# The start of a four-stage kernel: tokens' loads alone in the first block, weights' loads in the second, and the first normalisation by quarters

**Profiler page.** One profiled execution on the slowest core, in us unless ns is written; L12 is line 12 of the kernel. 1 busy time (PEld: TensorE's weight loads), 2 busy tenths in 40 slices (PEclk: granted clock), 3 DMA queues, 4 the chain that ended last, 5 costly groups with the idle time before them and its releaser, 6 DMA issues. The chain is left out here.

```text
span 1261.1 us, 22750 instructions
## 1 busy us (share of the span) xinstructions
PE 1138.9 (90%) x8114; PEld 952.0 (75%) x8114; DVE 779.9 (62%) x2361; ACT 617.8 (49%) x1207; POOL 426.6 (34%) x475
## 2 busy tenths in 40 slices
PE   4899999995799999993899999999999459999996
PEld 3677777774799999982688888788887349999996
DVE  3577777773265645444588788788777436566634
ACT  2577777772243535331556556555555024444542
POOL 1355555553141411105354354364243225111101
PEclk9699999999799999995899999999999659999999
DMA  3200000001210000001000000000000112000000
GB/s 81 66 1 0 0 0 0 0 1 34 59 43 1 2 1 1 1 1 50 1 2 26 1 1 26 1 1 1 1 1 1 34 42 60 2 9 1 10 1 17
DMA packets 23626, 18.37 MB, mean 15 GB/s; under 512 B 3400, under 2 KB 22384, under 8 KB 23536
## 3 DMA queue, kind: packets, MB, share of 16 engines
q1 hardware_dynamic: 23536, 17.19, 4.6%
HBM read 16.13 MB, written 1.05 MB: 14 GB/s over the span
## 5 line engine op out<-in xcount | busy, mean ns | idle before, releaser
L625 DVE SCALAR_TENSOR_TENSOR tokens_a<-ps,gates,tokens_a 128x128 f32<-128x128 f32 x512 | 144.2, 345 | 211.9 <-PE ps L521 209.0
L313 POOL TENSOR_TENSOR probs<-probs,rden 128x1024 f32<-128x1024 f32 x64 | 121.1, 1893 | 146.2 <-DVE rden L291 146.2
L418 POOL TENSOR_TENSOR norm<-norm,neg_half 128x4 f32<-128x4 f32 x36 | 36.6, 1016 | 361.5 <-DVE norm L414 361.5
L551 ACT ACTIVATE tokens_b<-ps,cols 128x512 f32<-128x512 f32 x128 | 81.0, 683 | 125.3 <-PE ps L513 125.3
L551 ACT ACTIVATE f_hidden<-ps,cols 128x512 f32<-128x512 f32 x128 | 80.9, 683 | 101.4 <-PE ps L513 101.4
L521 PEld LDWEIGHTS ps<-f_W,f_hidden 128*128 128x128 f32 x1024 | 124.1, 192 | 5.2
L521 PEld LDWEIGHTS ps<-e_W,tokens_b 128*128 128x128 f32 x1024 | 124.0, 192 | 5.0
L242 ACT ACTIVATE probs<-ps,nm 128x256 f32<-128x256 f32 x256 | 118.1, 481 | 13.3 <-DVE nm L285 13.3
L521 PE MATMUL ps<-e_W,tokens_b 128*128 128x128 f32 x1024 | 124.4, 275 | 0.0
L521 PE MATMUL ps<-f_W,f_hidden 128*128 128x128 f32 x1024 | 124.4, 275 | 0.0
L235 ACT COPY probsT<-ps 128x1024 f32<-128x1024 f32 x64 | 64.8, 1013 | 70.7 <-PE ps L207 70.6
(11 more groups left out here) (230 smaller groups left out, 2692.0 us busy)
## 6 DMA issues: line engine op xcount, KB each, us to landing
e_W<-in_L_ffn_w_dram SPq DMA_DIRECT2D x32, 128.0 KB, 2.3
f_W<-in_L_ffn_w_dram SPq DMA_DIRECT2D x32, 128.0 KB, 2.4
m_cw<-in_L_attn_conv_w_dram SPq DMA_DIRECT2D x4, 768.0 KB, 4.1
in_all<-in_L_attn_in_w_dram SPq DMA_DIRECT2D x1, 1288.0 KB, 7.0
x_all<-in_L_attn_X_dram SPq DMA_DIRECT2D x4, 256.0 KB, 3.7
out_dram<-x_all SPq DMA_DIRECT2D x4, 256.0 KB, 2.3
Wq<-in_L_attn_Wq_dram SPq DMA_DIRECT2D x1, 512.0 KB, 5.3
Wpost<-in_L_attn_Wpost_dram SPq DMA_DIRECT2D x4, 128.0 KB, 5.3
```

The source lines that it names most:

```text
L313: g.tensor_tensor(slot, slot, rden[:, j1 % 4, :].rearrange("p (w o) -> p w o", o=1).broadcast_to([P, W, 256]), ALU.mult).then_inc(s["n_rea ...
L551: last = a.activation(self.mem.hidden[:, k % 2, h, :], self.H[:, k % 2, h, :], self.func, bias=self.bias_of(n, h))
L625: last = v.scalar_tensor_tensor(out=acc[:, t, :], in0=self.Y[:, j % 2, t * P:(t + 1) * P], scalar=self.gates(of)[:, t, gate:gate + 1], in1 ...
```

**Timings so far.**

| what | value |
|---|---|
| time, median of 3 runs | 1261.98 us (1257.09 to 1262.55) |
| the profiled execution | 1262.82 us, span 1261.1 us |
| TensorE (PE) busy, whole span | 1138.9 us, 90% |
| VectorE (DVE) busy, whole span | 779.9 us, 62% |
| first 15 us of the span: PE busy, DVE busy | 0.07 us, 6.54 us |
| the 7 us from 15 to 22: PE busy | 7.00 us |

**Reference program.**

```python
def _layernorm(x, axis=-1, eps=1e-05):
    m = jnp.mean(x, axis=axis, keepdims=True)
    v = jnp.var(x, axis=axis, keepdims=True)
    return (x - m) / jnp.sqrt(v + eps)

# attention, on X = _layernorm(x)
Q = (X @ Wq).reshape(n, s, NUM_GROUPS, HEADS_PER_GROUP, KEY_WIDTH)
K = (X @ Wk).reshape(n, s, NUM_GROUPS, KEY_WIDTH)
V = (X @ Wv).reshape(n, s, NUM_GROUPS, VALUE_WIDTH)
...
x = L0_attn_X
x = x + _layernorm(_L0_attn_ref(_layernorm(x, axis=-1), L0_attn_Wq, L0_attn_Wk, L0_attn_Wv, L0_attn_Wpost), axis=-1)
```

**Modification.** The loads of the weights move from the first block into the second, where SyncE issues them while the other engines work. Wv gets a semaphore of its own, and the products with it wait for that one alone; the attention waits for the other seven loads as it begins. The first normalisation goes by quarters of four tiles: statistics of quarter 0, then of quarter g followed by the normalisation of quarter g - 1, with one power -1/2 for each quarter. The helper functions `layer_norm_stats` and `layer_norm_power` go away, since their bodies are now in place.

```diff
-    normalised_transposes(nc, mem, "a0", x_all, nT, mem.tokens_a, G * E, [w["Wv"][:]], w["attn_in"], w["attn_in_n"],
-                          to=mem.big_c, x_in=mem.x_in)
+    normalised_transposes(nc, mem, "a0", x_all, nT, mem.tokens_a, G * E, [w["Wv"][:]], w["values_in"], 16,
+                          to=mem.big_c, x_in=mem.x_in, more_loads=weight_loads)
...
+            pe.wait_ge(w["attn_in"], w["attn_in_n"])
             project(0, 0, 0)
...
-            layer_norm_stats(v, mem, name, lambda t: x_all[:, t, :], arrived)
-            for t in range(16):
-                v.wait_ge(rstd_ready, t // 8 + 1)
-                v.tensor_scalar(tokens[:, t, :], x_all[:, t, :], mem.mv[:, t, 0:1], mem.rstd[:, t:t + 1],
-                                ALU.subtract, ALU.mult).then_inc(n_ready, 1)
+            def statistics(g):
+                v.wait_ge(x_in[g], 16)
+                for t in range(4 * g, 4 * g + 4):
+                    v.bn_stats(mem.stats[:, t, :], x_all[:, t, :]).then_inc(bn, 1)
+                v.wait_ge(bn, 4 * g + 4)
+                for t in range(4 * g, 4 * g + 4):
+                    v.bn_aggr(mem.mv[:, t, :], mem.stats[:, t, :]).then_inc(merged, 1)
+                v.wait_ge(merged, 4 * g + 4)
+                v.tensor_scalar(mem.var[:, 4 * g:4 * g + 4], mem.mv[:, 4 * g:4 * g + 4, 1], EPS, None, ALU.add).then_inc(var_ready, 1)
+
+            def normalise(g):
+                v.wait_ge(rstd_ready, g + 1)
+                for t in range(4 * g, 4 * g + 4):
+                    v.tensor_scalar(tokens[:, t, :], x_all[:, t, :], mem.mv[:, t, 0:1], mem.rstd[:, t:t + 1],
+                                    ALU.subtract, ALU.mult).then_inc(n_ready, 1)
+
+            statistics(0)
+            for g in range(1, GROUPS):
+                statistics(g)
+                normalise(g - 1)
+            normalise(GROUPS - 1)
             v.wait_ge(n_ready, 16)
+
+        @block.sync
+        def _(sp):
+            more_loads(sp)
 
         @block.gpsimd
         def _(g):
-            layer_norm_power(g, mem, rstd_ready)
+            for q in range(GROUPS):
+                cols = slice(4 * q, 4 * q + 4)
+                g.wait_ge(var_ready, q + 1)
+                g.tensor_tensor(mem.rstd[:, cols], mem.var[:, cols], mem.neg_half[:, cols], ALU.pow).then_inc(rstd_ready, 1)
...
+        def weight_loads(sp):
+            sp.dma_start(w["Wv"][:], t["L0_attn_Wv"]).then_inc(w["values_in"], 16)
+            wk = t["L0_attn_Wk"].rearrange("d (g e) -> d g e", g=4)
+            for r in range(2):
+                sp.dma_start(w["Wkk"][:, :, r, :], wk).then_inc(w["attn_in"], 16)
+            sp.dma_start(w["Wq"][:], t["L0_attn_Wq"]).then_inc(w["attn_in"], 16)
+            wpost = t["L0_attn_Wpost"].rearrange("(g u c e) d -> u c e g d", g=4, u=2, c=2)
+            for u in range(2):
+                for c in range(2):
+                    sp.dma_start(w["Wpost"][64 * u:64 * u + 64, c::2, :], wpost[u, c]).then_inc(w["attn_in"], 16)
```

More of the change, by code:

```diff
@@ L66, in sem, with attention @@
         return self.sems[-1]
[L69 to L94, removed]
+def attention(nc, mem, x_all, w, weight_loads, later_loads):
     NB, TPB = 8, 2
@@ L315, in _, with normalised_transposes @@
             steps(g, emit, 3)
-def normalised_transposes(nc, mem, name, x_all, nT, tokens, width, products, weights_in, weights_n, to, x_in):
+def normalised_transposes(nc, mem, name, x_all, nT, tokens, width, products, weights_in, weights_n, to, x_in, more_loads):
     GROUPS = 4
     ps, ident = mem.ps, mem.ident
-    mem.var_ready = mem.sem(name + "_var_ready")
-    rstd_ready = mem.sem(name + "_rstd_ready")
+    bn, merged, var_ready, rstd_ready = (mem.sem(name + "_" + s) for s in ("bn", "merged", "var_ready", "rstd_ready"))
     n_ready, nT_mm, nT_sb, l_mm, copy_sb = (mem.sem(name + "_" + s) for s in ("n_ready", "nT_mm", "nT_sb", "l_mm", "copy_sb"))
@@ L340, in _ @@
         def _(v):
-            def arrived(t):
-                if t % 4 == 0:
-                    v.wait_ge(x_in[t // 4], 16)
-            layer_norm_stats(v, mem, name, lambda t: x_all[:, t, :], arrived)
-            for t in range(16):
-                v.wait_ge(rstd_ready, t // 8 + 1)
-                v.tensor_scalar(tokens[:, t, :], x_all[:, t, :], mem.mv[:, t, 0:1], mem.rstd[:, t:t + 1],
-                                ALU.subtract, ALU.mult).then_inc(n_ready, 1)
+            def statistics(g):
[17 more added lines that the diff above has]
+            normalise(GROUPS - 1)
             v.wait_ge(n_ready, 16)
+        @block.sync
+        def _(sp):
+            more_loads(sp)
         @block.gpsimd
         def _(g):
-            layer_norm_power(g, mem, rstd_ready)
+            for q in range(GROUPS):
+                cols = slice(4 * q, 4 * q + 4)
+                g.wait_ge(var_ready, q + 1)
+                g.tensor_tensor(mem.rstd[:, cols], mem.var[:, cols], mem.neg_half[:, cols], ALU.pow).then_inc(rstd_ready, 1)
         @block.tensor
@@ L1603, in program @@
         mem.x_in, mem.consts_ready = [mem.sem(f"x_in{g}") for g in range(4)], mem.sem("consts_ready")
-        w["attn_in"], w["attn_in_n"] = mem.sem("attn_in"), 8 * 16
+        w["attn_in"], w["attn_in_n"], w["values_in"] = mem.sem("attn_in"), 7 * 16, mem.sem("values_in")
         ident_zero = mem.sem("ident_zero")
@@ L1664, in _ @@
                     sp.dma_start(x_all[:, 4 * g:4 * g + 4, :], x[:, 4 * g:4 * g + 4, :]).then_inc(mem.x_in[g], 16)
[L1665 to L1673, removed]
             @block.vector
@@ L1692, in _ @@
                                 fill=1.0, base=0, channel_multiplier=1).then_inc(mem.consts_ready, 1)
-        attention(nc, mem, x_all, w, later_loads)
+        attention(nc, mem, x_all, w, weight_loads, later_loads)
         mem.end_phase()
```

**Predicted.** The prediction took the start's chain, TensorE waiting for the first four normalised tiles, as the bound. TensorE beginning 7 us earlier, partly given back, left 5.5 us at the first product: 1262 - 5.5 = 1256.5 us, range 1251.5 to 1261.

**Outcome.** Run time stayed within half a per cent, down by 0.38%.

The changed kernel takes 1256.89 us in the median of 12 runs (1253.77 to 1258.20), the kernel before 1261.66 us (12 runs, 1257.09 to 1262.55). The ratio is 0.9962 with a 95% interval of 0.9953 to 0.9971, which is 4.8 us less (3.7 to 5.9). The profiled execution took 1257.45 us, its span is 1255.7 us.

What follows compares the result with a forecast made beforehand.

Steps and rivals of the forecast that it cites:

- 5.5 had been forecast: Kernel start: first product at about 11.3 us against 16.78, 5.5 us gained, all passed to the end.
- VectorE was to start when the first quarter of tokens lands: First block: VectorE no longer waits for the weights' issue; first quarter lands at about 3.9 us, gaining 4.9 us.
- TensorE was to begin at 7.9 us: First normalisation: it starts at about 6.6 us and TensorE 1.25 us later, at about 7.9, 7 us earlier.
- the sum: Path to TensorE's start: two quarters' statistics, 2.6 us, power at most 1.65 us mostly hidden, then 1.25 us to TensorE.
- About 1.5 us was to be given back: Before group 1's normalisation (1.05 us): VectorE's statistics of 1.3 us put its transposes at about 10.3, first product about 11.3.
- TensorE was to set the pace as before: From the first product on, TensorE sets the pace as before; no further gain or loss claimed.
- TensorE is busy from its start to the attention without a break: Kernel before: from the first four normalised tiles at 14.94 us to the attention, TensorE is busy without a break.
- The gap in TensorE's work: Before group 1: may move the step from the first product's half rate (3.45 against 1.89 us), up to 1 us either way.
- The way to slower: TensorE stays at lower rate through four products into attention: 5 us here, as much or more behind, some 1268; slower 0.04.
- the other weights land in time and cost nothing: Weights other than Wv, before the attention: they have 10 us to land and cost nothing.
- The gain was to reach the end undiminished: From the start to the kernel's end: the gain passes on whole, 1262 - 5.5 = 1256.5 us.

**Why the prediction was right.**

The kernel became 4.8 us faster, where 5.5 had been forecast from the start of the trace. The main cause is the wait of all engines for SyncE. Before, the first block did not end until SyncE had issued eight weight loads, so VectorE started at 8.81 us, although the tokens' loads were issued from 0.8 us on and landed 3.1 to 4.5 us after issue. With the weights' loads moved into the next block, Wv on its own semaphore and the normalisation left by halves, the kernel took 1256.46 us, ratio 0.9959 (0.9946 to 0.9972) to the kernel before; with the quarters alone and the loads left in the first block it took 1261.89 us, ratio 1.0001 (0.9991 to 1.0011). The loads and that semaphore are the whole of what the time can resolve. In the trace they bring the attention forward by 4.69 us, from 27.64 to 22.95, and the quarters by another 0.9, to 22.02.

Point by point:

- VectorE was to start when the first quarter of tokens lands, at about 3.9 us. It started at 3.76 us, and the trace names that landing as what it waited for.
- TensorE was to begin at 7.9 us, 7 us earlier, by two quarters' statistics and one normalisation. It began at 7.80. Not in the sum was that Wv, now issued at 3.29 us and landing 4.2 us later, arrives at 7.5 us, hardly sooner: a still faster normalisation would have found TensorE waiting for Wv. The trace names that landing as what released TensorE's first weight load, at 7.77 us.
- About 1.5 us was to be given back, because VectorE takes the statistics of the third quarter before it normalises the second, which TensorE's second transposes need. The transposes came at 10.13 us (10.3 forecast) and the first product at 11.04 (11.3). This was tested: with the statistics of two quarters ahead of their two normalisations the gap of 1.23 us went away, the first product started at 9.82 us and the attention at 20.92 instead of 22.02 us.
- From the first product on, TensorE was to set the pace as before. From there to the attention's first projection it took 10.98 us, against 10.86 before. The gain there was 5.62 us. The words that TensorE is busy from its start to the attention without a break were not quite right: it stood still for 1.36 us at the block's end, before and after alike.
- The gap in TensorE's work was said to be able to shift the moment at which its rate doubles, worth up to 1 us. The moment did shift by about that much, but the gap alone doesn't set it: with a gap of 1.24 us and the loads in the first block the first product took 2.80 us, with one of 1.23 and the loads moved 3.57, and without a gap 3.45 before the change and 3.61 with halves and the loads moved. What sets it stays open. The Trainium skill, "TensorE: Matmul & The Clock Gate", section "What's actually happening", says that the number of slow matmuls at a kernel's start varies from run to run of one kernel; the spread of 2.80 to 3.78 us over the six traces fits that but doesn't test it, since each is of another kernel.
- The way to slower, that TensorE stays slow through all four products and on into the attention, did not come true: the second product took 1.89 us before and after.
- That the other weights land in time and cost nothing holds only because Wv got a semaphore of its own. With one semaphore for all eight loads TensorE began at 13.47 us, released by the last load of Wpost, the attention at 26.51, and the kernel took 1261.76 us, ratio 1.0002 (0.9992 to 1.0013). Moving the loads without that split gains nothing measurable; before the change the common semaphore was harmless, since the last load landed at some 12.8 us (issued at 7.5, landing 5.3 later) and the first tiles were ready only at 14.9.
- The gain was to reach the end undiminished. Of 5.62 us at the attention's start, 5.4 are left in the span (1261.1 and 1255.7 us) and 4.8 (3.7 to 5.9) in the medians. On the way the lead of the changed kernel's profiled execution over that of the kernel before went to 6.6 us at the attention's last product and 4.9 us at the next transposes, with a drop of TensorE's clock that these runs can't put down to the change or to the single execution (last section). So "undiminished" is shown to within some 1 us and no closer: with the loads in the first block and with one semaphore for all loads, the attention began 0.99 and 1.13 us earlier than before, and the medians show none of it.

The Trainium skill, "DMA: Bandwidth & Descriptors", section "Rules for kernel authors", advises to issue a DMA early, compute, and wait on its semaphore late. The changed kernel, which issues while VectorE works, bears that out; the kernel before had issued just as early, but the other engines could not compute meanwhile, and that was its 5 us.

**What to carry to other kernels.**

In a block that all engines leave together, the issue of loads is work like any other: a queue engine that still issues holds up engines whose data has landed, so loads that are not needed yet go where the others have work, and what is needed first gets a semaphore of its own. When a producer is cut into smaller pieces, look at the consumer's second piece, not its first: TensorE began 2.3 us earlier with quarters than with halves, and 0.9 us of it was left at the first product. A gain at the very start can be read to a tenth of a microsecond in the trace, where the time of the kernel, with 4 to 12 runs, shows it only within 1 to 2 us.

**What the runs showed of the hardware that was not expected.**

TensorE's granted clock dropped to its lower level at the same place in the program in five of the six traces and not in the sixth. The place is the product of the attention's output with Wpost, 64 matmuls. It took 7.41 us before, at a granted clock of 1.00 (2.4 GHz), and 9.04 us in the changed kernel, where the clock stood at 0.50 (1.2 GHz) in the product's first microseconds and at 1.00 after them. The view of windows in the changed kernel (us, then busy time of PE, PEld, DVE, ACT and POOL, granted clock, DMA share, GB/s), for the stretch ahead of the product, the product as a whole and two stretches in it:

```profile
288.00:290.74 2.74, 0.97 (x8) 0.31 (x5) 0.42 (x1) 0.49 (x3) 0.00 (x0) 1.00 0.00 0
290.74:299.78 9.04, 9.04 (x64) 8.85 (x64) 0.00 (x0) 0.06 (x1) 0.00 (x0) 0.81 0.41 119
291.00:294.00 3.00, 3.00 (x16) 3.00 (x16) 0.00 (x0) 0.00 (x0) 0.00 (x0) 0.50 0.51 150
295.00:299.00 4.00, 4.00 (x38) 4.00 (x38) 0.00 (x0) 0.00 (x0) 0.00 (x0) 1.00 0.27 79
```

In the kernel before, ahead of the product and the product:

```profile
294.59:297.33 2.74, 0.97 (x9) 0.31 (x5) 0.42 (x1) 0.49 (x3) 0.00 (x0) 1.00 0.00 0
297.33:304.74 7.41, 7.41 (x64) 7.22 (x64) 0.00 (x0) 0.06 (x1) 0.00 (x0) 1.00 0.51 145
```

TensorE had been busy for 0.97 of the 2.74 us ahead of the product in both, so that doesn't tell the two apart. The product took 8.54 us with the loads alone moved, 8.81 with the quarters alone, and 9.04 both with the other order on VectorE and with one semaphore. So all five traces of kernels that hold a part of the change have the drop, and the one trace of the kernel before has not; with one trace of each it can't be told whether the drop goes with the change or with the single execution. It is the 1.6 us by which the changed kernel's lead shrank behind the attention.

A second such place lies in the Mamba layers. There the clock dropped before the change too, in the same stretch, and only the execution with the loads alone moved was spared. The same stretch of 80 us and a part of it, first in the changed kernel and then in the one with the loads alone moved:

```profile
614.70:694.70 80.00, 78.12 (x536) 64.22 (x536) 59.22 (x150) 44.32 (x62) 34.73 (x38) 0.96 0.03 11
616.00:622.00 6.00, 6.00 (x34) 4.82 (x35) 0.44 (x1) 1.45 (x2) 0.00 (x0) 0.50 0.00 0
```

```profile
616.00:696.00 80.00, 78.43 (x558) 64.88 (x559) 61.83 (x151) 45.25 (x64) 37.84 (x41) 1.00 0.03 11
617.00:623.00 6.00, 6.00 (x53) 4.83 (x53) 2.98 (x4) 2.35 (x4) 1.61 (x2) 1.00 0.00 0
```

With the clock at 1.00 throughout, 558 matmuls fit instead of 536, and from the first product of the Mamba layers to the last it took 372.0 us instead of 375.1. Why the clock drops in one execution and not in another is not settled by these runs. The runs of one kernel differ by as much: the changed kernel's fastest, 1253.77 us, had a mean granted clock of 0.948, its median ones, 1256.89 us, 0.945.

At the start of the kernel the first product's matmuls took about twice as long as those of the second (3.57 and 1.89 us for eight), while the view of windows gives a granted clock of 1.00 for that stretch. That 1.00 is not a reading: the first record of the clock in the changed kernel's trace begins at 14.43 us, just where the matmuls become faster (the transposes at 14.44 us take 0.60 us for four, those at 10.13 us took 1.11), and the view counts time without a record as 1.00. Until then the rate is to be read from the durations.
